# Dense node pass of a graph network: interleaved statistics, relu by chunk, 128-row bias products, residual on VectorE

## What was changed

Statistics: one `bn_stats` reads the tile's two rows interleaved (`p f j`), so that its even and odd halves are the two rows, and its six numbers (count, mean, sum of squares for each) replace two `bn_stats` and two `bn_aggr`. They lie in PSUM. The relu runs once per chunk of 500. The addition for `v` moves from GpSimd to VectorE. `one3` and `bias3` have 128 rows, all but 3 of them zero.

```diff
-            ch.step(dve.memset(env["one3"][:, :], 1.0))
+            ch.step(dve.memset(env["one3"][:, :], 0.0))
+            ch.step(dve.memset(env["one3"][0:3, :], 1.0))
+            ch.step(dve.memset(env["bias3"][:, :], 0.0))
...
-            "one3": sb("one3", [3, 128], BF16), "bias3": sb("bias3", [3, F], BF16),
+            "one3": sb("one3", [128, 128], BF16), "bias3": sb("bias3", [128, F], BF16),
...
-    y, z = ph.sb("y", [128, AHEAD, KH, CH]), ph.sb("z", [128, RING, KH, HC])
+    y, z = ph.sb("y", [128, AHEAD, KH, CH]), ph.sb("z", [128, 2, KH, CH])
-    st, mv = ph.sb("stats", [P, RING, J, 6]), ph.sb("mv", [P, LONG, J, 2])
+    st, st2 = ph.ps("stats", [P, LONG, J, 3]), ph.ps("stats2", [P, LONG, J, 3])
...
             def relu(at):
+                if at.slot(PAIR) == 1:
+                    return
-                wait(act, s_zp, at.count(1, 1 - RING))
+                wait(act, s_zp, at.count(1, 2 - RING))
                 for m in range(KH):
-                    act.activation(z[:, s, m, :], y[:, c, m, HC * h:HC * h + HC], ACT.Relu, bias=aff[:, 3, m:m + 1],
+                    act.activation(z[:, at.slot(RING) // 2, m, :], y[:, c, m, :], ACT.Relu, bias=aff[:, 3, m:m + 1],
                                    scale=aff[:, 2, m:m + 1]).then_inc(s_z, 1)
...
-                    for j in range(J):
-                        dve.bn_stats(st[:, s, j, :], rows[:, at.slot(ring), j, :]).then_inc(s_st, 1)
+                    dve.bn_stats(st[:, l, :, :].rearrange("p j n -> p (j n)"),
+                                 rows[:, l, :, :].rearrange("p j f -> p f j")).then_inc(s_st, 1)
...
-                    for j in range(J):
-                        dve.bn_aggr(mv[:, at.slot(ring), j, :], st[:, s, j, :]).then_inc(s_mv, 1)
...
-                    dve.tensor_scalar(q[:, p, k, :], mv[:, both_long(at), :, 1], m, a, ALU.mult, ALU.add).then_inc(s_q, 1)
+                    dve.tensor_scalar(q[:, p, k, :], st[:, both_long(at), :, 2], m / F, a, ALU.mult, ALU.add).then_inc(s_q, 1)
...
-                                             in1=mv[:, both_long(at), :, 0], op0=ALU.mult, op1=ALU.mult).then_inc(s_nm, 1)
+                                             in1=st[:, both_long(at), :, 1], op0=ALU.mult, op1=ALU.mult).then_inc(s_nm, 1)
...
+            def residual(at):
+                dve.wait_ge(s_el, at.count(1, 1))
+                dve.wait_ge(s_x3, at.count(J, J))
+                wait(dve, s_out, at.count(J, J - J * LONG))
+                dve.tensor_tensor(v[:, l, :, :], el[:, s, :, :], x3[:, l, :, :], ALU.add).then_inc(s_v, 1)
...
-            run_stages(dve, [(14, means2), (2, add), (12, stats2), (10, elus), (2, stats1), (12, aggregate2), (4, means), (2, aggregate1),
+            run_stages(dve, [(14, means2), (2, add), (12, stats2), (10, elus), (2, stats1), (10, residual), (4, means),
                              (12, variances2), (2, variances1)], tiles, tiles, LONG, LONG)
...
-                pool.tensor_tensor(v[:, at.slot(LONG), :, :], el[:, s, :, :], x3[:, at.slot(LONG), :, :], ALU.add).then_inc(s_v, 1)
-            run_stages(pool, [(11, add), (16, outs), (6, first)], tiles, tiles, LONG, LONG)
+            run_stages(pool, [(16, outs), (6, first)], tiles, tiles, LONG, LONG)
```

More of the change, by code:

```diff
@@ L273, in _ @@
                 ch.step(dve.tensor_scalar(part[:, :], part[:, :], env["ident"][0:3, n:n + 1], None, ALU.mult))
-                ch.step(dve.tensor_copy(env["bias3"][:, :], part[:, :]) if n == 0 else
-                        dve.tensor_tensor(env["bias3"][:, :], env["bias3"][:, :], part[:, :], ALU.add))
+                ch.step(dve.tensor_copy(env["bias3"][0:3, :], part[:, :]) if n == 0 else
+                        dve.tensor_tensor(env["bias3"][0:3, :], env["bias3"][0:3, :], part[:, :], ALU.add))
             for w, n, out in ((w_gat, 1, w_gat[:, :, F:F + 4]), (w_gat, 0, env["w_gat_s"][:, :, :]),
@@ L1165, in pairs_only @@
         return lambda at: step(at) if at.slot(PAIR) == 1 else None
-    st2, mv2 = ph.sb("stats2", [P, RING, J, 6]), ph.sb("mv2", [P, LONG, J, 2])
     q2, lnq2, r2, nm2 = (ph.sb(n, [P, LONG, J]) for n in ("q2", "lnq2", "r2", "nm2"))
@@ L1173, in nodes @@
         ph.sem(n) for n in ("z", "zp", "u", "q", "r", "nm", "x1", "x3", "x3T", "x3T_copied", "xp", "exp", "elu", "v", "q2", "r2", "out"))
-    s_st1, s_st2, s_mv1, s_mv2, c_ra, c_rb, s_hold, s_hold_p = (
-        ph.sem(n) for n in ("stats1", "stats2", "mv1", "mv2", "rsqrt_a", "rsqrt_b", "hold", "hold_pool"))
+    s_st1, s_st2, c_ra, c_rb, s_hold_p = (ph.sem(n) for n in ("stats1", "stats2", "rsqrt_a", "rsqrt_b", "hold_pool"))
     s_nm2 = ph.sem("nm2")
@@ L1189, in load @@
                                  x_v[at.col, a:a + n, :, :].rearrange("o p j f -> (o p) j f")).then_inc(s_x[c], 16)
-                wait(sp, s_z, at.count(4, 4 - 4 * AHEAD))
+                wait(sp, s_z, at.count(2, 2 - 2 * AHEAD))
                 sp.dma_start(y[:, c, :, :].rearrange("p k n -> p (k n)"),
@@ L1214, in turn_z @@
             def turn_z(at):
-                s, b = at.slot(RING), at.slot(2)
-                pe.wait_ge(s_z, at.count(2, 2))
+                c, h, b = at.slot(RING) // 2, at.slot(2), at.slot(2)
+                pe.wait_ge(s_z, at.uses(PAIR, KH, KH))
                 wait(pe, s_u, at.count(1, -1))
                 for j in range(J):
+                    n = HC * h + P * j
                     for k in range(KH):
-                        mm = pe.transpose(zp[:, b, j, 128 * k:128 * k + 128], z[:, s, k, P * j:P * j + P], env["ident"][:, :])
+                        mm = pe.transpose(zp[:, b, j, 128 * k:128 * k + 128], z[:, c, k, n:n + P], env["ident"][:, :])
                 mm.then_inc(s_zp, 1)
@@ L1246, in relu @@
             def relu(at):
-                s, c, h = at.slot(RING), at.slot(2 * AHEAD) // 2, at.slot(2)
+                if at.slot(PAIR) == 1:
+                    return
+                c = at.slot(2 * AHEAD) // 2
                 act.wait_ge(s_y[c], at.uses(2 * AHEAD, 16, 16))
-                wait(act, s_zp, at.count(1, 1 - RING))
+                wait(act, s_zp, at.count(1, 2 - RING))
                 for m in range(KH):
-                    act.activation(z[:, s, m, :], y[:, c, m, HC * h:HC * h + HC], ACT.Relu, bias=aff[:, 3, m:m + 1],
+                    act.activation(z[:, at.slot(RING) // 2, m, :], y[:, c, m, :], ACT.Relu, bias=aff[:, 3, m:m + 1],
                                    scale=aff[:, 2, m:m + 1]).then_inc(s_z, 1)
@@ L1303, in add, with stats_of @@
                 dve.tensor_tensor(u[:, at.slot(LONG), :, :], zp[:, b, :, :], x[:, l, :, :], ALU.add).then_inc(s_u, 1)
-            def stats_of(rows, ring, s_rows, st, s_st, s_mv):
+            def stats_of(rows, s_rows, st, s_st, free):
                 def stats(at):
-                    s = at.slot(RING)
+                    l = at.slot(LONG)
                     dve.wait_ge(s_rows, at.count(1, 1))
-                    wait(dve, s_mv, at.count(J, J - J * RING))
-                    for j in range(J):
-                        dve.bn_stats(st[:, s, j, :], rows[:, at.slot(ring), j, :]).then_inc(s_st, 1)
-                return stats
[L1314 to L1319, removed]
-                    for j in range(J):
-                        dve.bn_aggr(mv[:, at.slot(ring), j, :], st[:, s, j, :]).then_inc(s_mv, 1)
-                return aggregate
+                    free(at)
+                    dve.bn_stats(st[:, l, :, :].rearrange("p j n -> p (j n)"),
+                                 rows[:, l, :, :].rearrange("p j f -> p f j")).then_inc(s_st, 1)
+                return stats
             @pairs_only
@@ L1326, in variances1 @@
                 p = both(at)
-                dve.wait_ge(s_mv1, at.count(J, J))
+                dve.wait_ge(s_st1, at.count(1, 1))
                 wait(dve, s_r, at.uses(PAIR, 1, 1 - RING // PAIR))
                 for k, (m, a) in enumerate(((1.0, EPS), (1.0 + EPS + EPS * EPS, EPS ** 3))):
-                    dve.tensor_scalar(q[:, p, k, :], mv[:, both_long(at), :, 1], m, a, ALU.mult, ALU.add).then_inc(s_q, 1)
+                    dve.tensor_scalar(q[:, p, k, :], st[:, both_long(at), :, 2], m / F, a, ALU.mult, ALU.add).then_inc(s_q, 1)
             @pairs_only
@@ L1347, in elus @@
                                          scalar=1.0, in1=xp[:, b, :, :].rearrange("p j f -> p (j f)"), op0=ALU.min, op1=ALU.max).then_inc(s_el, 1)
+            def residual(at):
+                s, l = at.slot(RING), at.slot(LONG)
+                dve.wait_ge(s_el, at.count(1, 1))
+                dve.wait_ge(s_x3, at.count(J, J))
+                wait(dve, s_out, at.count(J, J - J * LONG))
+                dve.tensor_tensor(v[:, l, :, :], el[:, s, :, :], x3[:, l, :, :], ALU.add).then_inc(s_v, 1)
             @pairs_only
@@ L1351, in variances2 @@
                 p = both_long(at)
-                dve.wait_ge(s_mv2, at.count(J, J))
+                dve.wait_ge(s_st2, at.count(1, 1))
                 wait(dve, s_r2, at.uses(PAIR, 1, 1 - LONG // PAIR))
```

(17 more changed lines are left out.)

## The program it belongs to

```python
x = _layernorm(x + relu(batchnorm(h @ W2 + b2)))   # layer 0, every node
x = _layernorm(x + gat(x))                         # 0 is added where a node has no edge
x = _layernorm(x + attention(x))                   # 0 is added where a node has no edge
x = _layernorm(x + elu(x @ W + bias))              # layer 3, own loop only
```

## Where the time went without the edit

| what | us |
|---|---|
| median of three runs (4445.07 to 4457.47) | 4454.48 |
| the profiled execution, its span | 4452.6 |
| additions for `u`, first to last start | 1778.5 to 2529.2 |
| bias product of the node pass, mean of one | 0.318 |
| relu on 128x250, mean of one | 0.588 |
| relu-like activation on 128x500 in the stage before, mean of one | 0.769 |

### One profiled run, no edit

One profiled execution on the slowest core, in us unless ns is written; L12 is line 12 of the kernel. 1 busy time (PEld: TensorE's weight loads), 2 busy tenths in 40 slices (PEclk: granted clock), 3 DMA queues, 4 the chain that ended last, 5 costly groups with the idle time before them and its releaser, 6 DMA issues. The chain is left out here.

```text
span 4452.6 us, 92084 instructions
## 1 busy us (share of the span) xinstructions
PE 3421.2 (77%) x17524; PEld 2592.3 (58%) x17524; DVE 3237.9 (73%) x11747; ACT 2716.9 (61%) x6436; POOL 2920.4 (66%) x2826
## 2 busy tenths in 40 slices
PE   4899934444999998999999877777679858840687
PEld 2799932222788886666666555555478735530465
DVE  7788843333555565999999978988867787730798
ACT  0588822221566665899999867877867736630476
POOL 0366658887343433788888978888777646767476
PEclk9999965555999999999999977777799979975799
DMA  1688833332454444888888633333344447753344
GB/s 55 174 236 238 237 92 80 79 79 71 148 165 158 164 161 150 264 265 269 264 268 265 212 85 99 97 98 98 98 120 124 104 132 211 213 152 82 99 135 115
DMA packets 437548, 685.41 MB, mean 154 GB/s; under 512 B 171062, under 2 KB 284588, under 8 KB 437396
## 3 DMA queue, kind: packets, MB, share of 16 engines
q1 hardware_dynamic: 263572, 521.77, 38.2%
q0 software_dynamic: 173824, 162.17, 15.2%
HBM read 352.28 MB, written 339.16 MB: 155 GB/s over the span
## 5 line engine op out<-in xcount | busy, mean ns | idle before, releaser
L1097 POOL TENSOR_TENSOR mlp_r_parts<-mlp_r,mlp_r_parts 128x500 fp32r<-128x500 f32 x200 | 253.4, 1267 | 401.3 <-ACT mlp_r_parts L1083 392.2
L1238 PE MATMUL nodes_xp<-w_self,nodes_x3T 128*125 128x256 f32 x1600 | 443.2, 400 | 46.0 <-DVE nodes_elu L1346 46.0
L791 PE MATMUL gram<-gin_both,gin_am 125*128 125x257 f32 x404 | 206.0, 665 | 267.2 <-DVE gin_both L774 254.8
L1238 PEld LDWEIGHTS nodes_xp<-w_self,nodes_x3T 128*125 128x125 f32 x1600 | 268.0, 187 | 111.2 <-ACT nodes_x3T L1277 39.4
L791 PEld LDWEIGHTS gram<-gin_both,gin_am 125*128 125x128 f32 x404 | 118.1, 322 | 355.0 <-issue 323.7
L1122 DVE BATCH_NORM_STATS2 mlp_stats<-mlp_y 128x500 f32 (+1 forms) x200 | 136.3, 681 | 253.9 <-ACT mlp_y L1073 253.9
L179 POOL DMA_INDIRECT by_src<-rank_recs,rank_place x100 | 119.7, 1197 | 290.5 <-DVE rank_recs L512 289.9
L1392 POOL TENSOR_TENSOR nodes_v<-nodes_elu,nodes_x 125x512 f32<-125x512 f32 x200 | 253.5, 1268 | 79.4 <-ACT nodes_x L1270 40.4
L1036 PE MATMUL mlp_y<-mlp_hT,mlp_w 128*128 128x500 f32 x1200 | 296.6, 396 | 1.6 <-DVE mlp_hT L1116 0.8
L1036 PE MATMUL mlp_y<-mlp_r_parts,mlp_w 128*128 128x500 f32 x1200 | 287.4, 388 | 0.8 <-ACT mlp_y L1073 0.8
L572 PE MATMUL gram<-rank_xc 125*128 125x257 f32 (+1 forms) x1600 | 279.1, 328 | 0.0
(11 more groups left out here) (426 smaller groups left out, 11810.3 us busy)
## 6 DMA issues: line engine op xcount, KB each, us to landing
XX<-mlp_y SPq DMA_DIRECT2D x100, 500.0 KB
nodes_y<-XX SPq DMA_DIRECT2D x100, 500.0 KB
rank_xin<-x SPq DMA_DIRECT2D x100, 448.0 KB
XP<-rank_xc SPq DMA_DIRECT2D x100, 448.0 KB
mlp_h<-XP SPq DMA_DIRECT2D x100, 448.0 KB
nodes_x<-x SPq DMA_DIRECT2D x100, 448.0 KB
XX<-nodes_x SPq DMA_DIRECT2D x100, 448.0 KB
out<-nodes_out SPq DMA_DIRECT2D x100, 448.0 KB
```

The costliest lines, as they stand in the source:

```text
L791: mm = pe.matmul(gram[:, m, 0:F + 1], am[:, s, 128 * m:128 * m + 128], both[:, s, 0:F + 1], start=False, stop=True, skip_group_check=True)
L1097: pool.tensor_tensor(rp[:, s, 1, m, :], r[:, s, m, :], rp[:, s, 0, m, :], ALU.subtract).then_inc(s_rp, 1)
L1238: pe.matmul(xp[:, b, j, :], x3T[:, s, k, P * j:P * j + P], w_self[:, k, 0:F], start=(k == 0), stop=False)
```

## Timing with the edit

The edit hardly moved the run time (-0.18%).

The kernel after takes 4446.92 us (median of 20 runs, 4441.97 to 4453.32), the kernel before 4455.0 us (median of 20 runs): a ratio of 0.9982, 95% interval 0.9975 to 0.9989. It is faster, but by 0.18%, 8 us; 27 us were forecast.

What follows compares the result with a forecast made beforehand. The prediction took VectorE to bound the node pass: 1.7 us added less 1.95 removed, -0.25 us per two tiles, 25 us over the stage, with perhaps 1 or 2 us more from later stages; 4428 us, range 4400 to 4458.

Steps and rivals of the forecast that it cites:

- only VectorE's sum counts: Node pass: other engines' slack only widens, so VectorE's net of -0.25 us per two tiles is the gain.
- VectorE limits the pass before: Node pass: VectorE is the limit, busy 97.33 of 100 us, against TensorE 93.19, ScalarE 89.96 and GpSimd 88.73.
- The direction: Whole kernel: faster by over 0.3% chance 0.64, within 0.3% 0.22, slower by over 0.3% 0.14.
- the relu by chunk can only help: Node pass: the shorter relu only widens the slack of TensorE and GpSimd; no size of its own given.
- the residual addition costs VectorE 1.6 us for two tiles: Node pass, VectorE: two additions of 512 elements, 0.59 us each plus 0.2 us waiting for GpSimd, add 1.6 us.
- the mean scalings waited for GpSimd and would stop: Node pass, VectorE: with means in PSUM the wait goes, saving about 0.75 us per two tiles, third scaling included.
- Aggregations 0.94 us and statistics 0.25 us saved: Node pass, VectorE, per two tiles: eight aggregations removed, 0.94 us; four statistics of 512 replace eight of 256, 0.25 us.
- The reads of interleaved rows: Node pass, slower case: they are slower than contiguous ones and additions wait 0.5 us or more; 0.4 us more, 4494 us.
- The PSUM operands: Node pass, VectorE: PSUM operands of the small operations add 0.1 us per two tiles.
- The sum: Node pass, VectorE: 1.7 - 1.95 = -0.25 us per two tiles, 25 us over the stage.
- The bias product: Node pass: cheaper product only widens slack; the two later stages may gain 1 or 2 us, TensorE rarely their limit.
- The DMA engines as the next limit: Node pass: already 0.83 busy, the DMA engines may hold back a faster stage; no chance of its own given.

## Afterwards

### Why the prediction was right in its direction and wrong in its path and size

The node pass works on 200 tiles in pairs; a period is the time from one pair to the next, so 0.1 us of it is 10 us of the kernel.

**That only VectorE's sum counts, since the other engines just get more slack: wrong, and this is the step that failed.** The prediction added up what VectorE loses and gains and took the net as the gain. The main cause of the small gain is a ring of waits between ScalarE and VectorE, which the change left as long as it was. In one period of 7.58 us of the changed kernel ScalarE runs both rsqrts, exp, copy, x3, the chunk's relu and the next exp (5.37 us). VectorE then runs elu, statistics, the moved residual addition and the variance (2.21 us), for which ScalarE's rsqrt of the next pair waits. Before the change the same ring took 4.95 + 2.62 = 7.57 us. No engine is over 88% busy in the changed kernel. With the second norm's rsqrt and its mean scaling one turn later, and the work unchanged, the kernel took 4356.38 us, 0.9795 of before against 0.9982 for the change: 83 us that the ring had held back, from 8 us of gain to 91.

**That VectorE limits the pass before: right only in part.** It was busy for 97.33 of 100 us, but it shared the limit with the ring. ScalarE's second rsqrt waited for the variance in 65 of 65 pairs, and in 37 of 64 periods VectorE's second elu started just at the end of its exp, 0.15 to 0.22 us later than usual. Without that wait VectorE needed 7.4 us of the 7.57. The same delay of the rsqrt, made in the kernel before, gave no gain (4464.23 us, ratio 1.0020): it cut the ring, but it also let GpSimd's residual addition start just before the pair of mean scalings, which end only when the addition has ended, and the pair took 1.25 us instead of 0.88.

**The direction: partly luck.** The 4.4 us by which the node pass got shorter did not come from the periods that make up most of it, 7.56 to 7.60 us before and 7.58 to 7.60 after. There were fewer of the longer ones: from 1900 to 2400 us, 23 of 64 (7.82 to 8.12 us) before, 16 of 65 (7.87 to 7.89 us) after. Why was not tested.

**That the relu by chunk can only help: wrong.** It saves ScalarE work, 1.40 us for a chunk instead of 0.98 us for each of two tiles. But all of it falls in the turn that also holds both rsqrts, between a rsqrt that has just been waited for and an exp that VectorE waits for. ScalarE's part of the ring grew by 0.42 us, from 4.95 to 5.37, while the other turn got idle time. With the relu per tile again the kernel took 4413.1 us (0.9919), 28 us faster than with the whole change.

**That the residual addition costs VectorE 1.6 us for two tiles: too much, and for the wrong reason.** It took 0.59 to 0.70 us to the next start, about 1.3 us for two; the waits for GpSimd were about 0.1 us at most where 0.2 each had been taken. Its harm in the changed kernel was its place in the ring: with the addition back on GpSimd VectorE's part of the ring was 1.61 us instead of 2.21, and the kernel took 4395.33 us (0.9883), 44 us faster than with it on VectorE. With the ring cut and the addition on VectorE the kernel is the fastest of all; no run had the ring cut and the addition on GpSimd.

**That the mean scalings waited for GpSimd and would stop: right, and larger than the term.** Before, two of them took 0.79 us to the next start and the third 0.43; with the mean in PSUM they took 0.13 and 0.07, so 1.0 us went where 0.75 had been put. Their durations ran from 0.145 to 0.824 us, with a median of 0.156: the first of a pair waited until GpSimd's addition of 1.27 us had ended, the second did not. Now the mean is 0.152, and it is 0.154 in the kernel before with the new statistics alone, where GpSimd still has its addition and is 94.48 us of 100 busy. The Trainium skill, "SBUF — State Buffer", section "Who interferes with whom", says that a VectorE instruction with two SBUF inputs contends with a GpSimd instruction that reads SBUF. The traces agree, in both directions: the 0.82 us above, and GpSimd's scaling for `x1`, whose mean rose from 0.553 to 0.662 us and longest from 0.574 to 1.109 us once VectorE had an addition with two SBUF inputs; with that addition back on GpSimd the mean was 0.557 us.

**Aggregations 0.94 us and statistics 0.25 us saved: about right.** They took 0.75 us to the next starts, and the statistics went from 4 x 0.66 to 4 x 0.61 us, 0.2 us. The reads of interleaved rows were not slower: 512 elements took 0.706 us, against 0.681 for 500 contiguous ones. The PSUM operands had been put at +0.1 us, which no row or run shows; the small variance steps that read them took 0.2 us less to the next starts, 0.21 us instead of 0.40.

**The sum.** By these sizes VectorE's work falls by 0.75 + 0.2 + 1.0 + 0.2 - 1.3 = 0.85 us for two tiles, not 0.25. That is 85 us over 100 pairs, and 91 us came once the ring was cut; the wait at the elu, some 0.1 us per pair before, is an estimate of the rest. So two errors stood against each other: the work saved was put far too low, 25 us, and that nearly all of it would be lost to the ring was not seen.

**The bias product: off the path, as said, with nothing to give.** On three rows again the kernel took 4445.04 us (0.9975), the same. The later stages did not gain their 1 or 2 us either: from the first gather transpose of the gat stage to the last store they took 1870.6 us before and 1871.1 us after.

**The DMA engines as the next limit: not reached.** They moved 267 GB/s before and after, busy for 0.83, and 304 to 306 GB/s in the fastest kernel, busy for 0.92 to 0.95; how much room is left there was not tested.

### What to carry to other kernels

When the busiest engine loses work, sum not only the next engine but the rings in the fixed order of steps: start at a wait of one engine for another (here rsqrt for variance, 20.3 us before), follow it round through all that lies between on each engine, and compare with the busiest engine's work. Half of a ring can be unmarked: compare the start of each step with the end of what it reads (here elu 0.03 us after exp), and the distance to the step before with its usual one. A step that costs less in total can cost more where it stands, as the relu here, when work from two turns is put into the one that lies in the ring. One lag more on a small step that closes the ring, where the buffers allow it, may be worth more than the work saved: here 83 us against 8.

### What the runs showed of the hardware

- A bf16 product with 3 contracted rows was dearer than one with 128 (125 columns of weights, 256 moved): 0.318 against 0.273 us in the records, and 87.2 against 7.3 us of idle time ahead of some 261 weight loads, 0.33 against 0.03 us each.
- One statistics instruction over two interleaved rows, with a stride of 1 KB between neighbours, took 0.706 us for 512 elements, against 0.681 us for 500 contiguous ones, and its even and odd halves replaced the aggregation of each row, 0.12 us each.
- A scaling of 4 elements with both inputs in SBUF that started while GpSimd's 1.27 us addition ran did not end before it: each pair of them ended some 0.09 us after the addition, in 64 of 64 pairs before and 62 of 62 with the rsqrt later (0.88 and 1.25 us a pair). With one input in PSUM none of their group means was above 0.154 us.
